# A graph layer on one core: 50 of 1612 row gathers taken from raw x during the node stage

### What does this kernel compute?

```python
# x (6250, 256) float32; src, dst (206250,) int32, dst sorted; edge_attr_128 (206250, 128)
h = jnp.maximum(_layernorm(x, axis=-1), 0.0)
node_t = h @ W_node + b_node                      # (6250, 256): the node table
edge_t = edge_attr_128 @ W_edge + b_edge          # (206250, 256)
messages = node_t[src] * edge_t                   # one gathered row for each edge
aggregated = jax.ops.segment_sum(messages, dst, num_segments=6250)
return x + aggregated @ W_out + b_out
```

### Which lines change?

The host hands over the source indices of the last two tiles of each of the 25 blocks as an array of its own, loaded first of all. In the node stage GpSimd gathers the rows of x for these 50 tiles into a buffer `raw`, ahead of its wait for the table; the edge stage gathers 62 tiles a block instead of 64. In each block the pair of raw tiles passes the node stage in pieces placed between the edge work: statistics and scales on VectorE, root, normalisation and a copy on ScalarE, transposition and product on TensorE, bias on VectorE, in place in `raw`; the last product of the block reads the rows there. To make room, x is no longer held in SBUF: it streams through a ring of four chunks, and each block loads its two tiles of x again for the residual. The table's rows are laid out so that a partition stores neighbouring rows. The clearing of the sums is shared by GpSimd, VectorE and ScalarE; the casts of `dst` and `base` go to ScalarE and the relative targets to VectorE; the indices are staged 16 at a time; `src` and `dst` load in two parts, the second behind the node stage, as do `w_out` and `b_out`; the flags for far targets are found inside the first two blocks.

```diff
+    RAW = 2 * NBLK
+    NCUT = 256
+    ZP, ZD, ZA = 2048, 5120, 2048
...
-        x_sb = sb("x_sb", [P, NT * D])
+        node_table = nc.dram_tensor("node_table", (NT * P, D), F32, kind="Internal").ap()
+        x_cols = x.rearrange("(p t) d -> p t d", t=NT)
+        table_cols = node_table.rearrange("(p t) d -> p t d", t=NT)
+
+        x_ring = sb("x_ring", [P, 4, 4, D])
+        raw = sb("raw", [P, RAW, D])
+        x_res = x_ring[:, 0, 0:2, :]
+        x_last = x_ring[:, 1, 0:3, :]
+        raw_h = x_ring[:, 2, 0:2, :]
...
+                if c >= 4:
+                    sp.wait_ge(h_ready, 2 * (c - 4) + 2)
+                sp.dma_start(x_ring[:, c % 4, 0:n, :], x_cols[:, t:t + n, :]).then_inc(x_loaded[c], 16)
...
+            sp.dma_start(src_early[:], src_raw).then_inc(raw_idx_loaded, 16)
             load_x(0)
...
+                if v == 5:
+                    sp.dma_start(dst_i[:, 0:NCUT], dst[:, 0:NCUT]).then_inc(dst_loaded, 16)
+                    sp.dma_start(src_all[:, 0:NCUT], src[:, 0:NCUT]).then_inc(idx_loaded, 16)
...
+            sp.dma_start(dst_i[:, NCUT:NTILE], dst[:, NCUT:NTILE]).then_inc(dst_loaded, 16)
+            sp.dma_start(src_all[:, NCUT:], src[:, NCUT:]).then_inc(idx_loaded, 16)
+            load_bias(2, b_out)
+            sp.dma_start(wo_sb[:], w_out.rearrange("(h p) d -> p h d", p=P)).then_inc(weights_loaded, 16)
...
+                    if c == 0 and not (isinstance(b, int) and b < 2):
+                        sp.wait_ge(out_ready, b - 1)
+                        sp.dma_start(x_res, rows_of(x, 2 * b - 4, 2)).then_inc(x_res_loaded, 16)
...
-            pool.memset(aggT[:], 0.0).then_inc(agg_zero, 1)
-
-            pool.wait_ge(consts_set, 3)
-            pool.wait_ge(dst_loaded, 16)
-            pool.tensor_copy(dst_f[:], dst_i[:]).then_inc(idx_cast, 1)
-            pool.wait_ge(base_loaded, 16)
-            pool.tensor_copy(base_f[:], base_all[:]).then_inc(idx_cast, 1)
-            pool.wait_ge(idx_cast, 2)
-            pool.tensor_tensor(rel[:].rearrange("p (k t) -> p k t", t=4), dst_f[:].rearrange("p (k t) -> p k t", t=4),
-                               base_f[:].unsqueeze(2).to_broadcast([P, 4 * IT, 4]), ALU.subtract).then_inc(rel_ready, 1)
-
+            pool.memset(agg_flat[:, 0:ZP], 0.0).then_inc(agg_zero, 1)
+            pool.wait_ge(raw_idx_loaded, 16)
+            for r in range(RAW):
+                pool.indirect_dma_start(out=raw[:, r, :], out_offset=None, in_=x,
+                                        in_offset=bass.IndirectOffsetOnAxis(ap=src_early[:, r:r + 1], axis=0)
+                                        ).then_inc(raw_landed, 16)
             for z in range(4):
...
+            def gather(b, c, s, tiles=TPG):
+                i = 4 * b + c
                 for j in range(tiles):
                     if j % 4 == 0:
                         if not (isinstance(i, int) and i == 0):
                             pool.wait_ge(msg_ready, 8 * i + 4 * s + 2 * (j // 4) - 6)
                         pool.sem_inc(gather_turn, 1)
...
+            def gather_block(b):
+                for c in range(4):
+                    pool.wait_ge(idx_staged, 4 * b + c + 1)
+                    gather(b, c, 0)
+                    gather(b, c, 1, 6 if c == 3 else 8)
+            gather_block(0)
+            with pool.Fori(1, NBLK) as b:
+                gather_block(b)
...
+            def raw_roots(b):
+                act.wait_ge(raw_moments, b + 1)
+                nc.scalar.activation(raw_root[:], raw_mv[:, :, 1], ACT.Sqrt, bias=eps_col[:, 0:1]).then_inc(raw_rooted, 1)
+
+            def raw_normalise(b):
+                act.wait_ge(raw_scaled, b + 1)
+                if not (isinstance(b, int) and b == 0):
+                    act.wait_ge(raw_turned, b)
+                for t in range(2):
+                    last = nc.scalar.activation(raw_h[:, t, :], raw[:, bass.ds(2 * b + t, 1), :].rearrange("p a d -> p (a d)"),
+                                                ACT.Relu, bias=raw_shift[:, t:t + 1], scale=raw_scale[:, t:t + 1])
+                last.then_inc(raw_h_ready, 1)
+
+            def raw_copy_hT(b):
+                act.wait_ge(raw_turned, b + 1)
+                nc.scalar.copy(hT_sb[:, 0, :, :], ps_B[:].rearrange("p (a n) -> p a n", a=4)).then_inc(raw_hT_ready, 1)
...
+            act.wait_ge(agg_zero, 2)
+            for z in range(4):
+                nc.scalar.copy(agg_flat[:, ZD + z * ZA:ZD + (z + 1) * ZA], agg_flat[:, 0:ZA]).then_inc(agg_zero, 1)
...
+            def find_far():
+                dve.wait_ge(idx_cast, 3)
+                relative(NCUT, NTILE)
...
+            def raw_statistics(b):
+                for t in range(2):
+                    last = nc.vector.bn_stats(raw_stat[:, t, :], raw[:, bass.ds(2 * b + t, 1), :].rearrange("p a d -> p (a d)"))
+                last.then_inc(raw_stats, 1)
+                dve.wait_ge(raw_stats, b + 1)
+                dve.sem_inc(vector_turn, 1)
+                for t in range(2):
+                    last = nc.vector.bn_aggr(raw_mv[:, t, :], raw_stat[:, t, :])
+                last.then_inc(raw_moments, 1)
+
+            def raw_scales(b):
+                dve.wait_ge(raw_rooted, b + 1)
+                nc.vector.reciprocal(raw_scale[:], raw_root[:]).then_inc(raw_inverse, 1)
+                dve.wait_ge(raw_inverse, b + 1)
+                nc.vector.scalar_tensor_tensor(out=raw_shift[:], in0=raw_mv[:, :, 0], scalar=-1.0, in1=raw_scale[:],
+                                               op0=ALU.mult, op1=ALU.mult).then_inc(raw_scaled, 1)
+
+            def raw_rows(b):
+                dve.wait_ge(raw_mm, b + 1)
+                nc.vector.tensor_tensor(raw[:, bass.ds(2 * b, 2), :], ps_B[:].rearrange("p (t d) -> p t d", t=2),
+                                        bias2[:, 0, :, :], ALU.add).then_inc(raw_ready, 1)
...
+                if (c, u, r) == (3, 3, 1):
+                    dve.wait_ge(raw_ready, b + 1)
+                    rows = raw[:, bass.ds(2 * b, 2), :]
...
+                            at = (c, 2 * u + r)
+                            if at == (0, 0):
+                                raw_statistics(b)
+                            if at == (0, 4):
+                                raw_scales(b)
+                            if at == (0, 7) and done:
+                                dve.wait_ge(aT_ready, b - 1)
+                            if at == (2, 1):
+                                raw_rows(b)
+                            if at == (2, 3) and done:
+                                bias_x(b)
+                            if at == (3, 2) and done:
+                                finish_block(b)
...
+            def raw_turn(b):
+                pe.wait_ge(raw_h_ready, b + 1)
+                if not (isinstance(b, int) and b < 2):
+                    pe.wait_ge(out_ready, b - 1)
+                for t in range(2):
+                    for h in range(H):
+                        last = nc.tensor.transpose(ps_B[:, (2 * t + h) * P:(2 * t + h + 1) * P],
+                                                   raw_h[:, t, h * P:(h + 1) * P], ident[:])
+                last.then_inc(raw_turned, 1)
+
+            def raw_product(b):
+                pe.wait_ge(raw_hT_ready, b + 1)
+                for t in range(2):
+                    for h in range(H):
+                        last = nc.tensor.matmul(ps_B[:, t * D:(t + 1) * D], hT_sb[:, 0, 2 * t + h, :], wn_sb[:, h, :],
+                                                start=(h == 0), stop=(h == H - 1))
+                last.then_inc(raw_mm, 1)
...
+                        edge_product(4 * b + c, j + 2)
+                        sum_pair(4 * b + c, j)
+                        if (c, j) == (1, 2):
+                            raw_turn(b)
+                        if (c, j) == (1, 6):
+                            raw_product(b)
+                        if (c, j) == (2, 5) and not (isinstance(b, int) and b < 2):
+                            block_product(b)
```

More of the change, by code:

```diff
@@ L5, with gnn_program @@
 QUAD = 4 * TE
-def gnn_program(nc, x, src, dst, base, edge, w_node, b_node, w_edge, b_edge, w_out, b_out, out):
+def gnn_program(nc, x, src, src_raw, dst, base, edge, w_node, b_node, w_edge, b_edge, w_out, b_out, out):
     import concourse.bass as bass
@@ L158, in gnn_program @@
         x_biased = sem("x_biased")
+        x_res_loaded = sem("x_res_loaded")
+        x_last_loaded = sem("x_last_loaded")
+        last_biased = sem("last_biased")
+        redo_x = sem("redo_x")
+        raw_idx_loaded = sem("raw_idx_loaded")
+        raw_landed = sem("raw_landed")
+        raw_stats = sem("raw_stats")
+        raw_moments = sem("raw_moments")
+        raw_rooted = sem("raw_rooted")
+        raw_inverse = sem("raw_inverse")
+        raw_scaled = sem("raw_scaled")
+        raw_h_ready = sem("raw_h_ready")
+        raw_turned = sem("raw_turned")
+        raw_hT_ready = sem("raw_hT_ready")
+        raw_mm = sem("raw_mm")
+        raw_ready = sem("raw_ready")
         out_ready = sem("out_ready")
```

(162 more changed lines are left out.)

159 lines of the change are left out of this document (78 added, 81 removed).

### Where does the old version spend its time?

How to read it: one execution, slowest core, us unless ns; L and a number is a source line. 1 busy time by engine, 2 the same in 40 slices (tenths; PEclk the granted TensorE clock), 3 DMA queues, 4 the chain that set the end, 5 groups by cost and what they waited for, 6 DMA issues and landing times.

```text
span 2116.2 us, 36423 instructions
## 1 busy us (share of the span) xinstructions
PE 1712.4 (81%) x10171; PEld 1491.2 (70%) x10171; DVE 911.2 (43%) x2030; ACT 531.1 (25%) x920; POOL 1545.3 (73%) x1625
## 2 busy tenths in 40 slices
PE   7887887887887887887887878878878878878787
PEld 6666776676776776776776767767767767767676
DVE  6543444444444444444444444444444444434443
ACT  5322222222222222222222222222222222222221
POOL 3377777777777777777777777777777777777774
PEclk9999899999999999999999999999999998999998
DMA  6555555555555555555555555555555555555553
GB/s 224 170 156 156 153 164 160 166 157 160 160 163 160 159 161 162 159 155 158 170 155 166 162 155 159 169 155 159 159 164 159 160 165 159 159 159 165 159 155 113
DMA packets 123610, 340.05 MB, mean 161 GB/s; under 512 B 30196, under 2 KB 44360, under 8 KB 123592
## 3 DMA queue, kind: packets, MB, share of 16 engines
q0 software_dynamic: 77376, 211.39, 35.3%
q1 hardware_dynamic: 39960, 122.42, 16.5%
q10 hardware_dynamic: 6256, 6.03, 0.8%
HBM read 326.92 MB, written 12.80 MB: 161 GB/s over the span
## 4 chain that ended last, share of the span: by engine, by line
POOL 44%; issue 28%; DMA 16%; PE 5%; DVE 4%; DVEq 2%; POOLq 1%; ACT 0%; ACTq 0%
POOL gathered L283 44%; DMA gathered<-node_table,src_stage 16%; DVE msg L479 3%; PE ps_E L627 2%; PE ps_A L667 1%; DVEq L484 1%; PE ps_E L653 1%; PE ps_E L617 1%; DMA x_sb<-in_x 1%; POOLq L288 0%; DVE src_stage L491 0%; PE ps_B L685 0%; DVEq L478 0%; DVE aggT L487 0%; DMA node_table<-msg 0%
## 5 line engine op out<-in xcount | busy, mean ns | idle before, releaser
L283 POOL DMA_INDIRECT gathered<-node_table,src_stage x1612 | 1527.3, 947 | 526.3 <-issue 446.9
L667 PEld LDWEIGHTS ps_A<-sel,msg 128*128 128x128 f32 x6448 | 881.7, 203 | 534.2 <-issue 436.8
L667 PE MATMUL ps_A<-sel,msg 128*128 128x80 f32 x6448 | 900.0, 286 | 383.4 <-DVE msg L479 382.3
L479 DVE TENSOR_TENSOR msg<-ps_E,gathered 128x512 f32<-128x512 f32 x806 | 553.8, 687 | 967.8 <-DMA gathered<-node_table,src_stage 901.7
L653 PE MATMUL ps_E<-we_sb,e_sb 128*128 128x256 f32 x3224 | 913.7, 408 | 0.6 <-issue 0.6
L349 ACT COPY ps_E<-bias 128x512 f32<-128x512 f32 x802 | 472.9, 590 | 1528.2 <-DVE msg L479 1528.2
L653 PEld LDWEIGHTS ps_E<-we_sb,e_sb 128*128 128x128 f32 x3224 | 584.8, 202 | 51.5 <-issue 1.3
L466 DVE TENSOR_TENSOR sel<-ps_I,rel 128x320 f32<-128x320 f32 x403 | 193.9, 481 | 34.8 <-ACT aT_sb L363 33.9
L487 DVE TENSOR_TENSOR aggT<-aggT,ps_A 128x160 f32 x403 | 129.6, 322 | 161.6 <-issue 105.8
L685 PE MATMUL ps_B<-wo_sb,aT_sb 128*128 128x256 f32 x192 | 53.0, 425 | 2.0 <-ACT aT_sb L381 2.0
L627 PE MATMUL ps_E<-wn_sb,hT_sb 128*128 128x256 f32 x196 | 50.7, 405 | 0.0
(11 more groups left out here) (50 smaller groups left out, 84.5 us busy)
## 6 DMA issues: line engine op xcount, KB each, us to landing
e_sb<-in_edge SPq DMA_DIRECT2D x202, 512.0 KB
gathered<-node_table,src_stage POOLq DMA_INDIRECT x1612
x_sb<-in_x SPq DMA_DIRECT2D x12, 512.0 KB, 4.2
node_table<-msg SPq DMA_DIRECT2D x24, 256.0 KB, 3.3
out<-out_sb ACTq DMA_DIRECT2D x23, 256.0 KB, 2.8
dst_i<-in_dst SPq DMA_DIRECT2D x1, 808.0 KB, 6.7
src_all<-in_src SPq DMA_DIRECT2D x1, 808.0 KB, 6.4
wn_sb<-in_w_node SPq DMA_DIRECT2D x1, 256.0 KB, 4.8
```

Of the source, the lines that this page charges most:

```text
L283: pool.indirect_dma_start(out=gathered[0:TE, s, j, :], out_offset=None, in_=node_table, in_offset=bass.IndirectOffsetOnAxis(ap=src_stage[0 ...
L479: nc.vector.tensor_tensor(msg[0:TE, q, :, :], ps_E[q][0:TE], gathered[0:TE, s, 2 * q:2 * q + 2, :], ALU.mult).then_inc(msg_ready, 1)
L667: last = nc.tensor.matmul(ps_A[u % 2][:, h, 0:WIN], msg[0:TE, j % 4, t, h * P:(h + 1) * P], sel[0:TE, u % 2, 2 * r + t, :], start=(r == 0 ...
```

### How long did it take before?

| | |
|---|---|
| time, median of 3 (lowest to highest) | 2112.82 us (2111.24 to 2117.42) |
| profiled execution: time, span | 2117.98 us, 2116.2 us |
| mean granted TensorE clock | 0.941 |
| busy PE, PEld | 1712.4 us (81%), 1491.2 us (70%) |
| busy DVE, ACT, POOL | 911.2 us (43%), 531.1 us (25%), 1545.3 us (73%) |
| DMA | 340.05 MB, mean 161 GB/s |
| chain that ended last | POOL 44%, issue 28%, DMA 16%, PE 5%, DVE 4% |

### What was expected?

GpSimd issuing gathers was taken to bound the kernel from first gather to last: 2112.8 - 62.6 for 50 fewer gathers + 4 for a later node stage = 2054 us, between 2045 and 2072.

### What happened to the run time?

The edit saved 2.9% of the run time.

The changed kernel takes 2051.71 us (median; 2049.81 to 2053.22) beside 2113.33 us of the kernel before on the same chip: a ratio of 0.9706, 95% interval 0.9689 to 0.9723, so 62 us less with an interval of 59 to 66 us.

A forecast was written before the change was run, and what follows sets the result against it.

The forecast's parts named there:

- The main cause: Edge stage: GpSimd issues gathers without a gap; 50 fewer at 1.252 us each take 62.6 us off the path.
- The early gathers: Node stage: 50 gathers issued in GpSimd's idle time, 62.6 us of issuing finished before 79 us; their DMA cost 23 us.
- The edge stage keeps GpSimd's pace: Edge stage: raw pair adds 2.75 us a block; TensorE about 70.7 us against GpSimd's 77.6 us.
- The feared case: Edge stage: eight raw-pair handovers delay each of 25 blocks 4 us, giving back 100 us, about 2154 us; chance of slower 0.05.
- the 4 us by which the node stage was to end later: Node stage: with the early gathers sharing the DMA engines, its end was estimated 4 us later.

### Why was the prediction right, and where it was wrong inside?

The main cause is the one that was forecast. In the edge stage GpSimd issues one gather each 1.25 us without a gap, and the change takes 50 of 1612 out of that train: 62.5 us. With the early gathers and all other parts of the change kept, but 64 tiles a block gathered in the edge stage again, the kernel took 2115.07 us, 1.0002 of the kernel before (0.9992 to 1.0011), where the changed kernel took 0.9706 of it. The difference, 2.96% of 2113 us or 62.6 us, give or take 4 us, is the price of 50 gathers. 2054 us were forecast and 2051.7 us measured.

**The early gathers are nearly free.** The forecast said that GpSimd would issue them in time it had spent waiting, and that the rest of the node stage would hide them. They are issued from 4.5 to 66.8 us, ahead of the first table gather at 72.9 us. Without them the kernel took 2053.0 us, the same within the measurement, and the first table gather came at 71.6 us; three profiles with them and the same node stage have it at 71.9, 72.0 and 72.9 us, 0.3 to 1.3 us later. The DMA share of 0.94 to 0.99 that they bring looks alarming beside 0.73 to 0.78 without them, but TensorE was busy 19.9 of 20 us from 20 to 40 us either way, and 19.0 against 19.9 us from 40 to 60 us. That the ring of loads of x and the four buffers of the stores take up the rest was not tested.

**The edge stage keeps GpSimd's pace.** The raw pair, the two early gathered tiles of a block, was estimated to cost TensorE 2.75 us a block; it took 3.1 us. TensorE was busy 67.1 us of 80 us from 1000 to 1080 us, and none of GpSimd's waits in the edge stage was longer than 0.3 us, the pause between any two gathers. The feared case, that the eight handovers of the raw pair hold the in-order queues up, did not happen; in the program each piece stands several steps behind the one that it waits for.

**The step that failed is the 4 us by which the node stage was to end later.** The estimate charged the early gathers' DMA traffic, which cost 0.3 to 1.3 us, and the first table gather came 6.3 us sooner. Two things that the forecast had not read in the trace made it so, worth 4.9 and about 2.4 us; their sum of 7.3 us fits the two other profiles of this node stage, where the first table gather came 7.2 and 7.3 us sooner.

- Before, GpSimd's subtraction of 3.06 us in the middle of the node stage held up a VectorE operation on two SBUF operands, which took 2.95 us instead of 0.16 us. TensorE waited 2.82 us, and its next product took 3.66 us instead of 1.9 us at a granted clock of 0.51, the 1.2 GHz level. The change moves the subtraction to VectorE. With that move alone in the kernel before, the first gather came 4.9 us sooner and the time fell to 0.9982 (0.9973 to 0.9992). The Trainium skill, "SBUF — State Buffer", section "SBUF: two separate sides", says that the two engines share a port pair which one of them holds for its whole instruction, among others when VectorE has two SBUF inputs and GpSimd's operation reads SBUF; the trace agrees, as the VectorE operation ended at 43.66 us and the subtraction at 43.65 us.
- Before, the last store of the table had 106 rows and took 4.26 us to land; the change pads the table, and the store has 128 rows and lands in 1.8 us. In the kernel before, with the subtraction moved, widening the store shortened the stretch from its issue to the first gather from 5.2 to 2.8 us. The new layout of the rows did nothing for it: with the old layout in the changed kernel the stretch was 2.9 us. The Trainium skill, "DMA: Bandwidth & Descriptors", section "Why a DMA increments its semaphore by 16 and not by 1", says that a copy runs on the largest number of DMA engines up to 16 that divides the slowest dimension of both its sides; that makes an estimate of 2 for 106 rows and 16 for 128. The trace agrees for the 106 rows: the DMA share of the 16 engines was 0.13 from 75.8 to 77.8 us, which is 2 of them.

**The train itself was taken to be even, and the change makes it less so.** The forecast had no term for it. In the changed kernel the gathers lose 7.7 us over an even 1.25 us each, against 3.4 us before. The second part of the subtraction and the whole test for far targets now run while gathers are being issued, and three of them took 2.19, 2.27 and 1.57 us instead of 0.95 us. With the test narrowed, the stretch from the first to the last gather shrank by 2.1 us. Most of the rest is the sum of x and bias on VectorE, which lengthened 13 gathers by 4.6 us in all, where before it lengthened 6 by 2.2 us. That the forecast's total came so close is partly luck: of the 6.3 us gained at the start 4.3 us were lost in the train, and the +4 us was wrong by 6 us in the profiled executions and by 3 us in the medians. With 64 tiles a block gathered in the edge stage again, everything else in the change, the raw pair's work included, came to 0.3 us, between 1.7 us less and 2.3 us more.

### What carries over to other kernels?

When one engine issues without a gap, price a change by the number of its issues in that stretch and their spacing, and look first at what it waits for before the stretch: work that doesn't depend on that wait can go in front of it almost for nothing. Read the pacing engine's waits before the chain that ended last, which here gave TensorE 19% of the span although no wait of GpSimd in the edge stage exceeded 0.3 us. Read too what the change moves off the other engines, since an instruction of 3 us on GpSimd cost the node stage 4.9 us, more than the 6.6 MB of gathers added there.

### What did the runs show of the hardware?

- VectorE's instructions with two SBUF operands held up a gather that GpSimd issued meanwhile, and in two cases the gather ended 0.82 us after the VectorE instruction: 142.92 + 1.57 against 141.83 + 1.84, 140.34 + 2.27 against 139.95 + 1.84. Each block's bias added to x in SBUF (0.68 us) lengthened a gather from 0.95 to about 1.3 us in 13 of 23 blocks. These 13, and three in the first block at 1.57 to 2.27 us, are the only gathers of the changed kernel's 1562 that took over 1.0 us, although the product of PSUM with gathered rows runs beside them 781 times.
- A 106-row store of 1 KB rows took 4.26 us from issue to landing, with a DMA share of 0.13 while its packets ran alone; one of 128 rows took 1.8 us in the changed kernel.
- A TensorE wait of 2.82 us was followed by a stretch of 3.4 us at a granted clock of 0.51, and by 1.00 again from 49 us on.
- Fifty gathers of 128 KB raised the DMA share of 40 us from 0.73 to 0.78 up to 0.94 to 0.99 and delayed the first table gather by 0.3 to 1.3 us.
